# A graph layer and a routed feed-forward: split of 13 to 12 blocks, gathers ahead of the branch, and the experts' code inside the branches

### What is the reference?

```python
n = layernorm(x)
agg = segment_sum(n[src] * edge_weight[:, None], dst, 3125)     # 50000 edges
x1 = x + agg @ gnn_weight                                      # 256 x 256
z = layernorm(x1)                                              # one batch of 3125 tokens
logits = mean(z, tokens) @ Wr + br                             # 8 experts
w = softmax(logits)
scale = where(w * 3125 > capacity, capacity / (w * 3125), 1)   # capacity 489
w = softmax(w * scale)
top_w, top_i = top_k(w, 2); top_w = softmax(top_w)             # the same 2 experts for all tokens
y = sum over the 2 experts of top_w[e] * (gelu(z @ W1[e] + b1[e]) @ W2[e] + b2[e])   # hidden 512
out = x1 + layer_norm(y + z, gamma, beta)
```

### Which lines change?

13 blocks are dense and 12 sparse (14 and 11 before). GpSimd issues the first 9 gathers ahead of the wait for the flag. The last operations on the dense slots go from GpSimd to VectorE, the check is counted one step later and the flag set three steps sooner in the order of steps. The feed-forward code of ScalarE, TensorE and VectorE stands in a function that is called inside both branches. The two experts are taken from the capped weights ahead of the second softmax. SyncE requests the z columns of the first two spans as soon as all sums are done, and `x1` after the first-layer weights. TensorE runs extra 128 x 128 matmuls into an unused bank between the last steps and in the router.

```diff
-DENSE = 14
+DENSE = 13
+FLAG_STEP = 2
+BUSY = (6, 22, 14)
...
-            def pass_blocks(order):
+            def pass_blocks(order, ahead):
...
                 for q, b in enumerate(order):
+                    if ahead and q == blocks - 2:
+                        fetch_ahead()
                     store_block(q, b)
...
+            def fetch_ahead():
+                last = max(q for q, e in enumerate(ends) if e[2] < 2 * SPAN_TILES)
+                sp.wait_ge(summed, blocks)
+                for r in range(Z_RING):
+                    sp.wait_ge(z_stored[r], 16 * len(range(r, last + 1, Z_RING)))
+                fetch_z(0)
+                fetch_z(1)
+
+            def all_stored():
                 for r in range(X_RING):
                     sp.wait_ge(x1_stored[r], 16 * len(range(r, blocks, X_RING)))
                 for r in range(Z_RING):
                     sp.wait_ge(z_stored[r], 16 * len(range(r, blocks, Z_RING)))
-                fetch_z(0)
-                fetch_x1(0)
-                fetch_x1(1)
+
+            def fetch_weights():
                 sp.wait_ge(route_v, ROUTE_TOP)
                 which = [sp.value_load(top_i[0:1, e:e + 1], min_val=0, max_val=experts - 1) for e in range(2)]
                 for e in range(2):
                     for h in range(HALVES):
...
-                fetch_z(1)
+                fetch_x1(0)
+                fetch_x1(1)
                 for e in range(2):
                     sp.dma_start(w2_raw[:, e, :, :],
...
             def place_dense(g):
...
-                pool.wait_ge(floored, 3 * h + 3)
-                d_five, d_first = tile_f[:, at], d_away[:, at]
-                pool.tensor_scalar(d_five, d_blk[:, at], float(TILE), None, ALU.mult).then_inc(away_set, 1)
...
+                pool.wait_ge(away_set, 5 * h + 4)
+                pool.tensor_tensor(d_rel[:, at], d_rel[:, at], found_t[:, at], ALU.add).then_inc(away_set, 1)
...
+            pool.wait_ge(z_cleared, 1)
+            pool.wait_ge(table_in, 32 * len(parts))
+            for c in range(RING):
+                gather(c)
             pool.wait_ge(flag_set, 1)
-            pool.wait_ge(table_in, 32 * len(parts))
             flag = pool.value_load(regular[0:1, 0:1])
             with pool.If(flag > 0):
-                for c in range(chunks_all):
...
+                for c in range(RING, chunks_all):
+                    gather(c)
...
+            def stay_busy(n):
+                for _ in range(n):
+                    pe.matmul(ps_adj[2][:, 0:P], ident[:, :], ident[:, :], start=True, stop=True)
+
+            def route(busy):
...
                 mm.then_inc(route_p, 1)
+                if busy:
+                    stay_busy(BUSY[1])
                 pe.wait_ge(route_v, ROUTE_DENSE)
                 pe.matmul(ps_r[:, 16:18], ones[0:1, :], top_w[:, :], start=True, stop=True).then_inc(route_p, 1)
                 pe.matmul(ps_r[0:experts, P:2 * P], dense[:, 0, :], ones[0:1, :], start=True, stop=True).then_inc(route_p, 1)
+                if busy:
+                    stay_busy(BUSY[2])
                 pe.wait_ge(route_v, ROUTE_DENSE + 2)
...
                     for q, _ in ended(s - 2):
+                        if s >= steps:
+                            stay_busy(BUSY[0])
                         turn_z(q)
-                route()
+                route(True)
+                feed_forward()
...
+            def place_slots(g):
+                at = slice(groups[g][1], groups[g][1] + groups[g][2])
+                h = [h for h in range(NGR) if groups[h][0] == "dense"].index(g)
+                dve.wait_ge(away_set, 5 * h + 5)
+                dve.wait_ge(floored, 3 * h + 3)
+                dve.scalar_tensor_tensor(out=d_lo[:, at], in0=d_blk[:, at], scalar=-float(BLK), in1=d_raw[:, 0, at],
+                                         op0=ALU.mult, op1=ALU.add)
+                dve.scalar_tensor_tensor(out=d_pair[:, at], in0=d_blk[:, at], scalar=float(TILE), in1=d_rel[:, at],
+                                         op0=ALU.mult, op1=ALU.add).then_inc(placed, 1)
+                dve.wait_ge(placed, h + 1)
...
-                     20: [lambda: make_hots(0)], 23: [lambda: make_hots(1)]}
+                     16: [lambda: place_slots(0)], 19: [lambda: make_hots(0)], 20: [lambda: place_slots(2)],
+                     21: [lambda: make_hots(1)], 23: [lambda: make_hots(2)]}
...
+            place_slots(4)
             for s in range(BANKS):
-                make_hots(s + AHEAD)
-                if s == 0:
+                if s == FLAG_STEP - 1:
                     count_found()
+                if s > 0:
+                    make_hots(s + AHEAD)
...
-                if s == BANKS - 2:
+                if s == FLAG_STEP:
                     set_flag()
...
-                step(dve.tensor_reduce(r_s[:, 2:3], r_w[:, :], AX.X, ALU.max))
-                step(dve.tensor_scalar(r_w[:, :], r_w[:, :], r_s[:, 2:3], None, ALU.subtract))
-                assert routed[0] == ROUTE_MAX1
-                dve.wait_ge(route_a, 2)
-                step(dve.reciprocal(r_s[:, 3:4], r_s[:, 3:4]))
-                step(dve.tensor_scalar(r_w[:, :], r_exp[:, :], r_s[:, 3:4], None, ALU.mult))
+
                 step(dve.max(top_v[:, :], r_w[:, :]))
                 step(dve.max_index(top_i[:, :], top_v[:, :], r_w[:, :]))
                 assert routed[0] == ROUTE_TOP
...
-                make_res(0, 0)
                 dve.wait_ge(route_p, 3)
                 step(dve.tensor_copy(top_wb[:, :], ps_r[:, 16:18]))
                 step(dve.tensor_copy(dense_b[:, :], ps_r[0:experts, P:2 * P]))
-                make_res(1, 1)
                 low_w1(0)
...
                 for n in range(1, 2 * HALVES):
                     low_w1(n)
+                make_res(0, 0)
+                make_res(1, 1)
...
                 route()
+                feed_forward()
```

More of the change, by code:

```diff
@@ L454, in _ @@
             with sp.If(flag > 0):
-                pass_blocks([e[2] for e in ends])
-                fetch_first()
+                pass_blocks([e[2] for e in ends], True)
+                all_stored()
+                fetch_weights()
             with sp.Else():
@@ L461, in _ @@
                     sp.dma_start(g_edge[0:BLK, :], edge_rows[bass.ds(BLK * c, BLK), :]).then_inc(gen_load, 16)
-                pass_blocks(list(range(blocks)))
-                fetch_first()
+                pass_blocks(list(range(blocks)), False)
+                all_stored()
+                fetch_z(0)
+                fetch_z(1)
+                fetch_weights()
             for q in range(2, spans + 1):
@@ L585, in _ @@
             cast_edges(2)
+            pool.memset(zeros[:, 0:ZERO_PART, :], 0.0)
             cast_edges(3)
+            place_dense(0)
             cast_edges(4)
-            place_dense(0)
             place_sparse(1)
@@ L596, in _, with gather @@
             pool.memset(z_sb[96:P, :, :], 0.0).then_inc(z_cleared, 1)
+            def gather(c):
+                if c >= RING:
+                    pool.wait_ge(taken, c - RING + 1)
+                pool.indirect_dma_start(
+                    out=raw[:, c % RING, :, :].rearrange("p h d -> p (h d)").bitcast(F32), out_offset=None, in_=table,
+                    in_offset=bass.IndirectOffsetOnAxis(ap=s_idx[:, c:c + 1], axis=0),
+                ).then_inc(gathered[c % RING], 16)
+            pool.wait_ge(z_cleared, 1)
+            pool.wait_ge(table_in, 32 * len(parts))
+            for c in range(RING):
+                gather(c)
             pool.wait_ge(flag_set, 1)
-            pool.wait_ge(table_in, 32 * len(parts))
             flag = pool.value_load(regular[0:1, 0:1])
             with pool.If(flag > 0):
-                for c in range(chunks_all):
[L603 to L608, removed]
+                for c in range(RING, chunks_all):
+                    gather(c)
             with pool.Else():
+                for r in range(RING):
+                    pool.wait_ge(gathered[r], 16)
                 with pool.Fori(0, general) as c:
@@ L703, in keep_b1, with set_lo @@
                 act.copy(b1_all[:, :, :].rearrange("p e f -> p (e f)"), ps_one[:, 256:256 + experts * FB]).then_inc(b1_kept, 1)
+            def set_lo(u):
+                n = min(BANK, TILES - BANK * (u % BANKS))
+                act.wait_ge(lo_made, u + 1)
+                if u >= 3:
+                    act.wait_ge(mapped, u - 2)
+                for t in range(n):
+                    at = TILES * (u // BANKS) + BANK * (u % BANKS) + t
+                    a = act.activation(lo_hot[:, u % 3, t, :], lo_bf[:, u % 3, :, t], ACT.Copy, scale=d_wgt[:, at:at + 1])
+                a.then_inc(lo_set, 1)
             among = {2: [lambda: root_batch(1)], 7: [lambda: root_batch(2)], 11: [lambda: keep_slots(0)],
@@ L719, in _ @@
                     part()
[L721 to L729, removed]
             def lay_bank(u):
@@ L775, in route, with feed_forward, gelu_span @@
                              ).then_inc(b1_picked, 1)
```

(173 more changed lines are left out.)

238 lines of the change are left out of this document (139 added, 99 removed).

### What does the profiler show before the change?

How to read it: one execution, slowest core, us unless ns; L and a number is a source line. 1 busy time by engine, 2 the same in 40 slices (tenths; PEclk the granted TensorE clock), 3 DMA queues, 4 the chain that set the end, 5 groups by cost and what they waited for, 6 DMA issues and landing times.

```text
span 527.6 us, 10179 instructions
## 1 busy us (share of the span) xinstructions
PE 470.5 (89%) x3575; PEld 456.7 (87%) x3575; DVE 381.2 (72%) x1005; ACT 305.1 (58%) x842; POOL 290.3 (55%) x288
## 2 busy tenths in 40 slices
PE   4996579999999999999899999933699999999993
PEld 3784579999999999999899999932699999999993
DVE  8863937787878778777777776344455789988975
ACT  2686645766676767666766756233474545544533
POOL 6669077777667667767577665600402235533442
PEclk9998679999999999999999999985799999999998
DMA  5796066777777777767768777728994011100112
GB/s 145 214 319 207 3 197 195 238 238 233 229 200 231 231 222 223 241 196 224 200 202 235 219 232 213 226 95 263 281 242 113 1 30 30 30 21 10 30 31 68
DMA packets 43989, 89.14 MB, mean 169 GB/s; under 512 B 5828, under 2 KB 27540, under 8 KB 43936
## 3 DMA queue, kind: packets, MB, share of 16 engines
q0 software_dynamic: 15984, 50.40, 32.7%
q1 hardware_dynamic: 27952, 38.07, 24.6%
HBM read 69.19 MB, written 19.25 MB: 168 GB/s over the span
## 4 chain that ended last, share of the span: by engine, by line
PE 71%; DVE 8%; DMA 6%; ACT 5%; POOL 4%; issue 4%; SPq 1%; POOLq 0%; ACTq 0%; DVEq 0%; PEldq 0%
PE ps_d L927 20%; PE ps_adj L916 13%; PE ps_s L942 11%; PE ps_adj L1021 9%; PE ps_d L1037 7%; PE ps_s L1037 6%; PE ps_t L1021 3%; DMA raw<-table,s_idx 2%; ACT lo_hot L728 2%; DMA e_raw<-in_edge_rows_dram,at_i 1%; PE ps_t L954 1%; DMA w_raw<-in_L_ffn_W_dram 1%; DMA z_cols<-z_ring 1%; PE ps_adj L884 1%; ACT z_ring L759 1%
## 5 line engine op out<-in xcount | busy, mean ns | idle before, releaser
L605 POOL DMA_INDIRECT raw<-table,s_idx x187 | 192.7, 1031 | 95.2 <-issue 47.8
L927 PE MATMUL ps_d<-y_rows,adj 125*125 125x256 f32 x1050 | 150.3, 291 | 0.5 <-DVE adj L1182 0.5
L728 ACT ACTIVATE lo_hot<-lo_bf,d_raw 128x125 f32<-128x125 bf16 x350 | 114.8, 399 | 32.1 <-DVE lo_bf L1170 31.8
L927 PEld LDWEIGHTS ps_d<-y_rows,adj 125*125 125x125 f32 x1050 | 132.5, 189 | 0.7 <-DVE adj L1182 0.7
L916 PE MATMUL ps_adj<-pair_hot,lo_hot 128*125 128x125 f32 x700 | 97.6, 283 | 8.8 <-ACT lo_hot L728 3.0
L916 PEld LDWEIGHTS ps_adj<-pair_hot,lo_hot 128*125 128x125 f32 x700 | 89.0, 197 | 10.7 <-issue 6.9
L738 ACT CAST adj<-ps_adj 125x500 fp32r<-125x500 f32 (+1 forms) x98 | 57.4, 585 | 53.8 <-PE ps_adj L916 53.7
L942 PE MATMUL ps_s<-raw,win_wgt 128*125 128x256 f32 x561 | 84.1, 282 | 4.4 <-DMA raw<-table,s_idx 2.8
L1182 DVE TENSOR_TENSOR adj<-ps_adj,adj 125x500 fp32r<-125x500 f32 (+1 forms) x98 | 60.8, 620 | 30.2 <-ACT adj L738 29.5
L942 PEld LDWEIGHTS ps_s<-raw,win_wgt 128*125 128x125 f32 x561 | 73.6, 186 | 6.0 <-issue 5.3
L1383 DVE TENSOR_TENSOR h_l<-h_x,h_h 128x378 fp32r<-128x378 f32 (+1 forms) x72 | 50.5, 702 | 20.9 <-ACT h_x L826 20.1
(11 more groups left out here) (219 smaller groups left out, 662.1 us busy)
## 6 DMA issues: line engine op xcount, KB each, us to landing
z_cols<-z_ring SPq DMA_DIRECT2D x25, 252.0 KB, 5.1
zt<-z_cols SPq DMA_DIRECT2D x8, 756.0 KB, 15.2
table<-y_rows SPq DMA_DIRECT2D x4, 1120.0 KB
x_ring<-in_x_dram SPq DMA_DIRECT2D x25, 125.0 KB
x_rows<-x_ring SPq DMA_DIRECT2D x25, 125.0 KB
raw<-table,s_idx POOLq DMA_INDIRECT x187, 4.2
x_sb<-x_rows SPq DMA_DIRECT2D x8, 336.0 KB
out_dram<-y_out SPq DMA_DIRECT2D x8, 336.0 KB
```

The costliest lines, as they stand in the source:

```text
L605: pool.indirect_dma_start(out=raw[:, c % RING, :, :].rearrange("p h d -> p (h d)").bitcast(F32), out_offset=None, in_=table, in_offset=bas ...
L728: a = act.activation(lo_hot[:, u % 3, t, :], lo_bf[:, u % 3, :, t], ACT.Copy, scale=d_wgt[:, at:at + 1])
L927: mm = pe.matmul(ps_d[i % 2][0:BLK, 0:dim], adj[0:BLK, i % 2, a, b, 0:BLK], y_rows[0:BLK, b, y, :], start=(b == 0 and n == 0), stop=(b == ...
```

### How fast was the old version?

| | us |
|---|---|
| time, median of 3 runs (lowest to highest) | 530.65 (529.12 to 531.75) |
| the profiled execution's own time | 529.77 |
| its span in the trace | 527.6 |

### Faster or slower?

The kernel now needs 3.8% less time.

| | before | after |
|---|---|---|
| time, median, us | 530.75 (529.12 to 531.75) | 510.52 (508.76 to 511.57) |
| ratio, 95% interval | | 0.9624 (0.9598 to 0.9651) |
| span of the profiled execution, us | 527.6 | 507.9 |

A forecast was written before the change was run, and what follows sets the result against it. TensorE was taken to bound the long stage of dense and sparse sums, waiting for other engines before it and between it and the experts; 9 us split, 6 us front and 9 us hand-over made 24 us: 507 us, range 498 to 518.

The forecast's parts named there:

- the split: Stage of the sums: one dense block traded for a sparse one shortens TensorE's work; counted as 9 us.
- the front: Up to the first dense matmul: gathers wait for neither flag nor branch, VectorE not for the check; 6 us.
- the hand-over: From last sum to experts: earlier indices, reordered z and x1 loads, no branch to leave, filler matmuls; 9 us.
- the price of 10.1 us: Stage of the sums: a dense block costs TensorE 17.7 us, a sparse one 7.6 us, by busy times.
- keeps a lead: GpSimd in the sums: 204 gathers at 1.33 us take 271 us, about the shortened stage, but start before the branch.
- The seven banks: In the front, ahead of the sums: the banks should take some 15 us instead of 20.
- filler matmuls: In the hand-over: extra matmuls keep TensorE's clock, which fell to 0.68, and give some 2 us.
- 11 visible ones: Hand-over: 9 us counted, less than 11 visible, because early z loads compete with the last z stores.
- the earlier indices: Hand-over: earlier expert indices, with reordered loads and no branch to leave, bring the first steady matmul block forward about 7 us.

### Why the prediction held in sum, and which term was wrong

The prediction was 507 us (498 to 518), a gain of 24 us; measured were 510.5 us, a gain of 20. It was a sum of three terms: the split of the blocks, the front (up to the first matmul of a dense sum), and the hand-over (from the last sum on).

What made the kernel faster is, for the most part, the stage of the sums, 281.1 us before and 271.2 after, and the front, 66.3 and 59.9. Two parts of the change carry most of that. With the split put back alone, the changed kernel is 5.6 us slower; with the flag and the gathers put as late as before, 5.9 us slower. The experts' code inside the branches is the third part shown: with it moved back behind the branch the kernel is 3.2 us slower. Each of these is known to within 2 to 3 us.

**The split, 9 us forecast.** The stage lost 9.9 us, but the split is not the whole of it. Alone on the old kernel it took 5.4 us off the stage and 5.3 us off the kernel; beside the rest of the change 6.6 and 5.6 us. Two things were wrong with the price of 10.1 us that the forecast started from. The groups' busy times that I divided overlap: the three kinds of matmuls add up to 150.3 + 97.6 + 84.1 = 332.0 us, more than the 281.1 us of the whole stage. Counted by instructions the work is smaller. A dense block has 125 matmuls and a sparse one 51; from 130 to 200 us, where TensorE hardly waits, both kernels run at 0.118 us a matmul, as the windows of the kernel before and of the changed one show:

```profile
130.00:200.00 70.00, 69.09 (x594) 68.55 (x593) 55.41 (x130) 48.88 (x150) 49.11 (x47) 1.00 0.74 223
```

```profile
130.00:200.00 70.00, 69.09 (x593) 68.56 (x592) 54.61 (x129) 47.75 (x147) 54.24 (x52) 1.00 0.80 245
```

So 74 matmuls fewer save 8.7 us, not 10.1. And the sums do not run at that rate throughout: what their length exceeds the number of matmuls times 0.118 us by is 9.6 us before, 12.9 us with the split alone, 14.3 us with the flag and the gathers late, 6.5 us with the split undone, 8.6 us after. With 12 sparse blocks GpSimd has to issue a gather every 1.33 us from the first to the last sum. It has little to spare unless it starts early, and part of the saving comes back as TensorE's waits for rows: 5.0 us with the split alone, 5.6 us with the flag and the gathers late, 1.1 us in the changed kernel.

**The head start of the gathers.** The prediction said that GpSimd "keeps a lead" and booked no time for it. The lead was worth time by itself: with the old 14 blocks and everything else of the change, the sums took 277.8 instead of 281.1 us, and TensorE's waits for rows in them 0.4 instead of 2.8 us. In the changed kernel the early flag is enough for it: with the gathers put back behind the flag alone, the first went out at 52.4 instead of 48.9 us, and the kernel took 510.8 us, the same. Only with the flag late as well (first gather at 60.3 us, 1.2 us ahead of the first dense matmul) did the kernel take 516.4 us. Whether gathers ahead of the branch would be enough beside a late flag was not run. So the stage came out near the forecast because an oversized split and an unbooked lead made up for each other: that is luck.

**The front, 6 us forecast, 6.4 us measured.** This term held. The seven banks were to take 15 us instead of 20: they begin at 45.3 us before and at 45.0 after, and the first dense matmul follows at 66.3 and at 59.9, so the stretch takes 21.0 and 15.0 us. In the kernel before, VectorE waited 7.09 us for the check in it, and TensorE 3.11 us for the check's sum and 2.89 us for the flag:

```profile
45.32 3.38 PE L916 MATMUL ps_adj<-pair_hot,lo_hot 128*125 128x125 f32 x16 [1.95 <-DVE pair_hot L1174]
...
53.54 0.19 PE L978 MATMUL ps_d<-ones,found_sum 128*1 128x1 f32 x2 [3.11 <-DVE found_sum L1153]
...
64.94 1.68 PE L916 MATMUL ps_adj<-pair_hot,lo_hot 128*125 128x125 f32 x8 [2.89 <-DVE regular L1233]
```

None of the three is left in the changed kernel, whose first bank is

```profile
44.95 3.58 PE L939 MATMUL ps_adj<-pair_hot,lo_hot 128*125 128x125 f32 x16 [3.07 <-DVE y_rows L1169]
```

With the flag and the gathers late, the first dense matmul moved back to 61.5 us, so about 2 us are the flag. The rest came with the check and with the slot operations and one-hot tiles that the change moved, and no run separates these.

**The hand-over, 9 us forecast, 3.4 us measured.** This is the step that failed: "Earlier expert indices, z requested before, x1 after, and no branch to leave bring the first steady matmul block forward by about 7 us; filler matmuls keep the clock [...] and give some 2 us". Up to the first expert matmul it held in kind: 3.7 us less, and a granted clock of 1.00 where it had been 0.61. The stall at the branch is gone, and that is shown (5.50 us of idle VectorE came back with the code behind the branch). What the prediction missed is what took its place. In the kernel before, GpSimd's bias adds ran from 368.08 to 375.21 us, for the most part while VectorE stood idle at the branch. The change moved the two spans of residual rows out of the router, where GpSimd had still been waiting for the bias, to just ahead of the first low halves. GpSimd's bias adds start on them at once, and VectorE's operations stretch beside them: a low half takes 0.55 us alone and up to 2.17 us there. TensorE was idle for nearly all of the time from 353.9 to 357.6 us, 3.38 us of it in a wait behind these operations; its granted clock was 0.50 (the 1.2 GHz level) from 359.7 to 365.7 us, and the first span took 19.2 us, nearly as long as before with the stall. With those adds held until the first span's low halves were made, the span took 14.9 us at full clock and the kernel 506.2 us, which is 4.4 of the 5.6 us that this term lacked; where the other 1.2 us are is open, and it is less than these times can tell. Requesting x1 later was not the cause: in that kernel the rows waited 0.43 us for it.

The Trainium skill has the case of the low halves in "SBUF — State Buffer", section "SBUF: two separate sides": VectorE and GpSimd share a pair of ports under a lock that is held for a whole instruction, and a VectorE operation with two SBUF inputs takes part in it against a GpSimd operation that reads SBUF. The trace agrees: beside adds of 2.06 and 2.13 us, low halves took up to 2.17 us, and 0.55 us without.

The fillers were not tested by themselves. That they hold the clock is read from the granted clock; what that is worth in time stays open. (The forecast called its 9 us less than 11 visible ones; the two parts that it names, 7 and 2, add up to 9.) The part of the earlier indices was small: counted from the end of the last sum, the indices stood after 8.6 us (9.9 before), and the weights were requested after 11.4 us (13.8 before). In the changed kernel the indices stand at 339.7 us and the weights are requested at 342.5; in between the last z store, issued at 336.8 us, lands (3.9 us from issue to landing in the median), and it is waited for as well.

### What carries over to other kernels?

When work is moved off one engine onto a producer (here from matmuls to gathers), the saving has to be counted by instructions at the rate of a stretch without waits, not by groups' busy times, which overlap, and the producer's own rate and start time set how much of it stays. Before moving an operation of VectorE to a new place, look at what GpSimd will start on its result there: in this kernel the two slowed each other, and TensorE, waiting behind them, lost half its clock for 6 us. Code that follows a long branch can be put inside it, at the price of a second copy.

### What did the runs show of the hardware?

VectorE's low halves, whose two operands lie in SBUF, ran at the pace of GpSimd's adds beside them. In the kernel with the adds held, they took 0.55 us before the first add and 1.95 to 2.19 us, about one for each add, once the adds ran one after the other; in the changed kernel the four of the first span took up to 2.17 us. By tile (min/median/max in ns, first and last start), the changed kernel and then, in two stretches, the one with the adds held:

```profile
L1382 DVE TENSOR_TENSOR h_l<-h_x,h_h x4: 540/1355/2174, 356.3 to 361.0; 128x378 fp32r<-128x378 f32 x4
```

```profile
L1383 DVE TENSOR_TENSOR h_l<-h_x,h_h x8: 547/550/554, 352.8 to 360.7; 128x378 fp32r<-128x378 f32 x8
...
L1383 DVE TENSOR_TENSOR h_l<-h_x,h_h x4: 1951/2186/2192, 361.7 to 367.8; 128x378 fp32r<-128x378 f32 x4
```

The residual rows, which read one tile and two columns of scalars, stretched too: 0.40 us alone and up to 1.89 us beside an add of 1.85 us. The adds paid less: 1.81 to 1.83 us in the kernel before and 2.06 to 2.15 us beside low halves.

Leaving the branch cost VectorE 5.50 us of idle time with nothing to wait for; the part of it that TensorE saw was 4.30 us. "Runtime: NRT & Kernel Launch" of the Trainium skill, section "Instruction fetch mechanics", says that a taken branch to code outside the window already fetched has to fetch it first. The runs agree in that VectorE's stretch stands only where code follows the branch; TensorE, which left the same branch, showed none, so that the fetch is its cause is not shown.
